# The Sinkhorn iterations on VectorE as two interleaved chains of two tiles, in place of one chain of four

### What is the reference?

```python
def sinkhorn_log(logits, num_iters=50, tau=0.1):
    Z = logits / tau                       # [tokens, 4, 4]
    def step(carry, _):
        u, v = carry
        u = -logsumexp(Z + v[..., None, :], axis=-1)
        v = -logsumexp(Z + u[..., :, None], axis=-2)
        return ((u, v), None)
    (u, v), _ = scan(step, (u0, v0), None, length=num_iters)
    return exp(Z + u[..., :, None] + v[..., None, :])

x_norm = x * rsqrt(mean(x * x, -1) + RMS_EPS)
H_res = sinkhorn_log((x_norm @ W_res.T).reshape(B, T, 4, 4) + H_res_base)
H_pre = softmax(x_norm @ W_pre.T + H_pre_base)
H_post = softmax(x_norm @ W_post.T + H_post_base)
H_res = (1 - g) * I + g * H_res            # g = sigmoid(gate)
y = einsum('btnc,btn->btc', x_streams, H_pre) @ W_branch
out = einsum('btij,btjc->btic', H_res, x_streams) + einsum('btc,btn->btnc', y, H_post)
```

### Which lines change?

In `vector_program` the six instructions of an iteration become twelve: each is issued for tiles 0 and 1 (g = 0) and then for tiles 2 and 3 (g = 1), on half of the same buffers, and waits for the instruction two places before it (`n_dv[0] - 1`) in place of the one before it. In `make_plan` the assumed length of an iteration is 1.45 in place of 1.7, which moves the due times of what follows it on all engines.

```diff
--- before.py
+++ after.py
@@ -191,7 +191,7 @@
     for q in range(4):
         evs = sorted(mm_due(q + 1, cb, t) for cb in range(8) for t in range(4)) if q < 3 else []
         steps = [("stats", 3.0), ("logits", 10.0)]
-        steps += [(("sink", it), 1.7) for it in range(SINK_ITERS - 1)] + [("coef", 3.0)]
+        steps += [(("sink", it), 1.45) for it in range(SINK_ITERS - 1)] + [("coef", 3.0)]
         for u in range(4):
             steps += [(("streams", u), 2.2), (("streams2", u), 2.7)]
             steps += [(("mix", u, r3, half), 2.45) for r3 in range(3) for half in range(2)]
@@ -1413,8 +1413,12 @@
         def cols(t44):
             return t44.rearrange("p a (i o) -> p a i o", o=1).broadcast_to([128, 4, 4, 4])
 
-        def rows(t44):
-            return t44.rearrange("p a (o i) -> p a o i", o=1).broadcast_to([128, 4, 4, 4])
+        def rows(t4):
+            return t4.rearrange("p a (o i) -> p a o i", o=1).broadcast_to(
+                [128, t4.shape[1], 4, 4])
+
+        def half(tile, g):
+            return tile[:, 2 * g:2 * g + 2]
 
         def col4(t4, n):
             return t4.rearrange("p (a o) -> p a o", o=1).broadcast_to([128, 4, n])
@@ -1520,25 +1524,33 @@
             for it in range(SINK_ITERS - 1):
                 yield PLAN[(q, ("sink", it))]
 
-                if it == 0:
-                    v.reduce_sum(Sm[:], Kp[:], AX.X).then_inc(s_dv, 1)
+                for g in range(2):
+                    if it == 0:
+                        continue
+                    v.tensor_tensor(half(Tb, g), half(Kp, g), rows(half(vb, g)), ALU.mult
+                                    )._wait_ge(s_dv, n_dv[0] - 1).then_inc(s_dv, 1)
                     n_dv[0] += 1
-                else:
-                    v.tensor_tensor(Tb[:], Kp[:], rows(vb[:]), ALU.mult)._wait_ge(
-                        s_dv, n_dv[0]).then_inc(s_dv, 1)
+                for g in range(2):
+                    v.reduce_sum(half(Sm, g), half(Kp if it == 0 else Tb, g), AX.X
+                                 )._wait_ge(s_dv, n_dv[0] - 1).then_inc(s_dv, 1)
                     n_dv[0] += 1
-                    v.reduce_sum(Sm[:], Tb[:], AX.X)._wait_ge(
-                        s_dv, n_dv[0]).then_inc(s_dv, 1)
+                for g in range(2):
+                    v.reciprocal(half(ub, g), half(Sm, g))._wait_ge(
+                        s_dv, n_dv[0] - 1).then_inc(s_dv, 1)
                     n_dv[0] += 1
-                v.reciprocal(ub[:], Sm[:])._wait_ge(s_dv, n_dv[0]).then_inc(s_dv, 1)
-                n_dv[0] += 1
-                v.tensor_tensor(Tb[:], Kp[:].rearrange("p a i j -> p a j i"), rows(ub[:]),
-                                ALU.mult)._wait_ge(s_dv, n_dv[0]).then_inc(s_dv, 1)
-                n_dv[0] += 1
-                v.reduce_sum(Sm[:], Tb[:], AX.X)._wait_ge(s_dv, n_dv[0]).then_inc(s_dv, 1)
-                n_dv[0] += 1
-                v.reciprocal(vb[:], Sm[:])._wait_ge(s_dv, n_dv[0]).then_inc(s_dv, 1)
-                n_dv[0] += 1
+                for g in range(2):
+                    v.tensor_tensor(half(Tb, g), half(Kp, g).rearrange("p a i j -> p a j i"),
+                                    rows(half(ub, g)), ALU.mult
+                                    )._wait_ge(s_dv, n_dv[0] - 1).then_inc(s_dv, 1)
+                    n_dv[0] += 1
+                for g in range(2):
+                    v.reduce_sum(half(Sm, g), half(Tb, g), AX.X)._wait_ge(
+                        s_dv, n_dv[0] - 1).then_inc(s_dv, 1)
+                    n_dv[0] += 1
+                for g in range(2):
+                    v.reciprocal(half(vb, g), half(Sm, g))._wait_ge(
+                        s_dv, n_dv[0] - 1).then_inc(s_dv, 1)
+                    n_dv[0] += 1
             v.wait_ge(s_dv, n_dv[0])
             yield PLAN[(q, "coef")]
             v.tensor_tensor(Tb[:], Kp[:], rows(vb[:]), ALU.mult).then_inc(s_dv, 1)
```

### Where does the old version spend its time?

One profiled execution on the slowest core, in us unless ns is written; L12 is line 12 of the kernel. 1 busy time (PEld: TensorE's weight loads), 2 busy tenths in 40 slices (PEclk: granted clock), 3 DMA queues, 4 the chain that ended last, 5 costly groups with the idle time before them and its releaser, 6 DMA issues.

```text
span 2369.5 us, 49299 instructions; the slowest of 8 cores (2345.5 to 2369.5 us)
## 1 busy us (share of the span) xinstructions
PE 2186.6 (92%) x18320; PEld 1316.8 (56%) x18320; DVE 1583.3 (67%) x3072; ACT 1170.0 (49%) x1604; POOL 120.2 (5%) x235
## 2 busy tenths in 40 slices
PE   4889899999998999998899999999999999999749
PEld 3777655667776677766554444454444444444313
DVE  5888545567777777776410138986788848874587
ACT  4888633455665566655432232575235542433323
POOL 0000111111110011100000000000000000000000
PEclk9999999999999999999999999999999999999879
DMA  9999688787878878789566787687767776597403
GB/s 261 312 295 295 126 129 119 118 126 117 121 117 121 115 124 126 121 99 110 184 197 213 217 258 244 235 279 245 274 205 250 265 267 231 183 311 234 160 1 142
DMA packets 92585, 447.00 MB, mean 189 GB/s; under 512 B 11360, under 2 KB 11520, under 8 KB 60672
## 3 DMA queue, kind: packets, MB, share of 16 engines
q0 software_dynamic: 26080, 164.85, 37.7%
q1 hardware_dynamic: 66272, 279.00, 36.3%
HBM read 482.80 MB, written 136.32 MB: 261 GB/s over the span
## 4 chain that ended last, share of the span: by engine, by line
PE 68%; DVE 16%; issue 5%; DMA 5%; ACT 5%; SPq 0%; DVEq 0%; ACTq 0%; POOLq 0%
PE psm L846 29%; PE psq L744 17%; PE pss L769 7%; PE pv L785 7%; DVE bn L1344 3%; PE psD L931 2%; DVE probs L1395 2%; DMA xt<-xk 2%; PE psy L946 2%; DVE Tb L1535 1%; DVE ub L1533 1%; DVE vb L1540 1%; DVE Sm L1538 1%; DVE Sm L1530 1%; DVE Tb L1527 1%
## 5 line engine op out<-in xcount | busy, mean ns | idle before, releaser
L846 PE MATMUL psm<-wsl,actT 128*128 128x512 bf16 x4096 | 926.9, 381 | 4.5 <-DVE xs L1408 4.5
L1395 DVE TENSOR_TENSOR probs<-pss,mask 128x1024 f32<-128x1024 f32 (+6 forms) x585 | 534.3, 938 | 199.7 <-PE pss L769 174.7
L1079 ACT ACTIVATE probsT<-probs 128x1024 bf16<-128x1024 f32 (+1 forms) x436 | 454.7, 1047 | 383.4 <-DVE probs L1395 378.8
L846 PEld LDWEIGHTS psm<-wsl,actT 128*128 128x128 bf16 x4096 | 389.9, 98 | 453.5 <-issue 23.3
L744 PE MATMUL psq<-lnT_own,wq_bf 128*128 128x512 bf16 x2048 | 511.9, 383 | 10.1 <-issue 5.5
L785 PEld LDWEIGHTS pv<-vt,probsT 128*128 128x128 bf16 x3446 | 229.3, 98 | 115.1 <-issue 31.6
L785 PE MATMUL pv<-vt,probsT 128*128 128x129 bf16 x3446 | 270.2, 221 | 23.0 <-issue 10.0
L1408 DVE TENSOR_TENSOR xs<-psm,xs 128x512 f32<-128x512 f32 x128 | 87.4, 687 | 292.3 <-PE psm L846 191.5
L769 PE MATMUL pss<-q_bf,kfm 128*128 128x128 bf16 x3446 | 266.1, 220 | 15.2 <-ACT q_bf L1057 7.4
L1095 ACT ACTIVATE xb<-xs,nm 128x512 bf16<-128x512 f32 x128 | 92.2, 720 | 378.6 <-DVE xs L1408 377.9
L744 PEld LDWEIGHTS psq<-lnT_own,wq_bf 128*128 128x128 bf16 x2048 | 185.8, 99 | 165.4 <-issue 17.0
(11 more groups left out here) (167 smaller groups left out, 1740.7 us busy)
## 6 DMA issues: line engine op xcount, KB each, us to landing
wsl<-wo_bf_d SPq DMA_DIRECT2D x64, 1024.0 KB, 6.7
wsl<-wbt_bf_d SPq DMA_DIRECT2D x64, 1024.0 KB, 7.4
xt<-xk SPq DMA_DIRECT2D x48, 1024.0 KB, 9.1
wq_bf<-wq POOLq DMA_DIRECT2D x128, 256.0 KB, 7.3
wo_bf_d<-wo POOLq DMA_DIRECT2D x32, 1024.0 KB, 11.4
wbt_bf_d<-wbt POOLq DMA_DIRECT2D x32, 1024.0 KB, 10.0
x_d<-xs SPq DMA_DIRECT2D x128, 256.0 KB, 7.6
xbuf<-x_d POOLq DMA_DIRECT2D x14, 2048.0 KB, 13.1
```

The source lines that it names most:

```text
L846: ins = pe.matmul(psm[t][:], actT[st % 2][:, f, 128 * t:128 * (t + 1)], wsl[k % 4][:, ff, :], start=(f == 0), stop=(f == NF - 1 and st < 2))
L1079: act.activation(probsT[:, n % 3, 0:w], probs[:, n % 2, 0:w], AF.Exp, scale=SLOPES[h]).then_inc(s_ex, 1)
L1395: ins = v.tensor_tensor(probs[:, n % 2, 128 * pos:128 * (pos + cnt)], pss[n % 2][:, 128 * pos:128 * (pos + cnt)], mask[:, 128 * b:128 * (b ...
```

### How long did it take before?

| | |
|---|---|
| time, median of 3 runs | 2370.88 us |
| profiled execution | 2371.46 us, span 2369.5 us |
| spans of the 8 cores | 2345.5 to 2369.5 us |
| busy share of the span | PE 92%, DVE 67%, ACT 49%, POOL 5% |
| chain that ended last, by engine | PE 68%, DVE 16%, issue 5%, DMA 5%, ACT 5% |

### What was predicted before the run?

It took VectorE's chain of small dependent instructions for tiles 12 to 15, followed by the psD products, as the bound where the change acts. Sum: 2370.9 - 11.2 (last Sinkhorn run) - 2 (earlier runs) = 2358 us, range 2345 to 2367.

### Faster or slower?

Run time stayed within half a per cent, up by 0.33%.

The change made the kernel a little slower: 2376.88 us against 2367.85 us (medians of 27 runs each), ratio 1.0033, 95% interval 1.0024 to 1.0043, which is 8 us. Some executions of every kernel run slower with a lower clock on the cores of one die or both; the medians take them in, the ratios and the traces leave them out. The profiled execution of the changed kernel spans 2370.8 us on its slowest core.

The account below looks back on a forecast made before the run.

Parts of the forecast that it names:

- The last Sinkhorn run: Tiles 12 to 15, after the last projection eviction: nothing covers this run; 49 iterations of 1.64 us are 80.4 us.
- the second chain rides in its shadow: VectorE's Sinkhorn iteration: two half-size starts take 0.22 us, about one instruction's latency plus release (0.19 + 0.035).
- 228 ns less per iteration: Last Sinkhorn run: 4 x 33 ns (multiplies, reductions) + 2 x 48 ns (reciprocals), times 49 = 11.2 us saved.
- The way to the other side that was named: VectorE: waiting instructions may not overlap, 2.6 us per iteration, 48 us more in tail, about 2425 us; slower by over 2%: 0.04.
- I put 2 us: Three earlier Sinkhorn runs beside the main matmuls: shorter VectorE work and the new issue order together gain 2 us.

### Why the prediction missed

The forecast was 2358 us, 13 us faster, range 2345 to 2367; measured were 2376.88 us, 8 us slower than before at a ratio of 1.0033. The main cause: the change also lowers the assumed length of a Sinkhorn iteration in the plan from 1.7 to 1.45 us, and the new order put FFN work of ScalarE and VectorE among the evictions and conversions of the main matmuls' results (psm), so that TensorE stopped and then ran in part at half clock. The first and the second main stage that run beside the FFN became 14.1 and 10.2 us longer, the third 4.7 us shorter, and the tail behind the last stage gave back only 11.5 us. With the old length put back and the two chains kept, the kernel took 2356.54 us, 0.9938 of before; with the new length alone and one chain it took 2422.74 us, 1.0221 of before.

Point by point:

- The last Sinkhorn run is wholly on the path. Right: it shrank from 79.8 to 67.5 us and the tail behind the last main stage from 159.9 to 148.4 us.
- A step costs the latency of one half-size instruction, and the second chain rides in its shadow. Right: two independent instructions start 0.12 us apart (0.11 was estimated), and a pair starts 0.22 to 0.24 us behind the pair before.
- 228 ns less per iteration, 11.2 us in the tail. Right in size, a little low: an iteration went from 1.64 to 1.38 us and the tail lost 11.5 us. The multiply over the transposed matrix fell by 61 ns in place of 33 (264 to 203 ns), the other multiply by 35, the reduction by 36, the reciprocal by 52 in place of 48.
- The way to the other side that was named, twelve latencies in a row for 2.6 us per iteration, did not happen; an instruction that waits does start while the one before it runs.
- "TensorE is busy for 92% of the span, so 11 us less on VectorE in each of them, and the new order of issue, can bring little: I put 2 us." This is the step that failed. The 92% bounds what can be gained, not what can be lost. Each engine issues in one fixed order, and TensorE's holds transposes that wait for ScalarE: for xb, its bf16 conversion of an evicted psm result, and for xbT, its copy of the transposed xb out of the one buffer psF that all these transposes share. The diff line on 1.45 was read as a harmless reordering; in the plan it moved the coefficients of quarters 0 to 2 from 108.8 to 94.3 us into a stage, ahead of the last evictions of a block of 16 groups of psm matmuls (planned to end at 98.4 us). In that place, near 97 us into the stage, and near 242 us, TensorE stopped for xb and xbT: in the first of these stages 12.1 us in waits of 0.4 us or more against 2.6 before, in the second 6.3 against 0.5, in the third 2.7 against 5.7 (medians of the eight cores).
- The term was 2 us of gain; it measured 14.1 + 10.2 - 4.7 = 19.6 us of loss. With the two chains and the old length, the three stages measured 257.6, 273.6 and 272.6 us against 261.3, 272.3 and 270.9, 0.7 us less in sum, and the whole came out at 0.62% (0.40 to 0.84), 14.7 us, where the forecast had 13.2. So the chains did what was forecast of them, and the new order was the miss.

The mechanism behind the loss was tested from its other side. With an empty 12.25 us put into the plan behind the tightly placed iterations the time was 0.9937 of before, the same as with the old length. The first stage was then 260.2 us: 15.2 us of the 17.8 that the new length costs there (275.4 against 257.6) come from the place of the steps behind the Sinkhorn run, and 2.6 from the closer iterations. The longest stop, 4.3 us on TensorE, stood where ScalarE wrote the two halves of lnb, the normalised output of a tile (2.1 us each), ahead of the copy xbT. Moving these halves, with the transposes that read them, 7 us later took 7.7 us off the first stage and 7.2 us off the second; the stop of 4.3 us and its stretch at half clock went. This was done in a kernel that had already moved ScalarE's four first terms of the mixing (1.24 us each) 5 us later, which by itself took 1.9 us off the first stage and none off the second. With both moved the time was 0.9961 of before, and the first stage still 265.8 us, 8.2 us above the kernel with the old length.

What stays open is how the collision near 97 us divides between VectorE's seven coefficient instructions and ScalarE's first terms, since no run moved the former alone. Open too is why 6.1 us of empty time in place of 12.25 gives only 8.3 of the 14.1 us back and makes the third stage 3.2 us longer than before: there the stops were smaller ones at other blocks (7.1 us in sum for xbT in the first stage of the slowest core).

The third stage shows the same from the other side. The kernel before has stops for xb and xbT of its own there, on most cores near 170 and 210 us into the stage, and the new order removed them; with the two chains and the old length they stayed (6.2 us of waits, the stage 272.6 us long). The FFN work of a tile and a block of psm take nearly the same time: before the change the mixing of the tiles of quarter 0 ended 35 us apart (1526.5, 1561.4, 1596.2, 1631.9 us on the slowest core), and the blocks of that stage took 30 to 35 us. So a shift of some us can bring a run of tiles into or out of step with the blocks. This is an argument from these times; in the first stage after the change the stops of 1.5 us and more stood at two places only.

### What carries over to other kernels?

In a kernel whose engines issue in an order fixed by assumed times, an assumed time is code: change it alone, measure it alone, and look at which instructions of the other engines change places before calling it bookkeeping. A chain of tiny dependent VectorE instructions gets shorter when it is split into two independent chains issued in turn, if two starts fit into one latency (here 2 x 0.12 us beside 0.184 to 0.203 + 0.035 us). A high busy share of the bounding engine says that little is to be won in a stage, and nothing on what a bad order can cost there.

### What did the hardware show unexpectedly?

Twelve VectorE instructions on 8 or 32 elements take 1.38 us where six on 16 or 64 took 1.64. The second of two independent ones starts 0.12 us behind the first, whose own latency is 184 to 203 ns; a dependent one starts some 0.035 us behind the end of what it waits for. The Trainium skill, page VectorE: DVE Perf Modes, section The DRAIN you can't avoid, has the next operation held until the pipe is empty, and one that is not held starting earlier; the rows here show the second. The Trainium skill, same page, section Rules for kernel authors, advises "Minimize op *count*, not sems" for chained operations. Here twice the count was faster, 0.9938 of before with nothing else changed, and the measurement decides for instructions of this size.

A stop of TensorE of 4.34 us went with 7 us at a mean granted clock of 0.53, in which eight psm matmuls took 3.39 us in place of 1.89. Over the first of the three stages, on the slowest core, TensorE stood 7.8 us longer and was busy 5.5 us longer for the same matmuls, so the slower clock added some 70% to what the stops cost.
